# Routed experts in groups of 32 slots, four groups side by side in TensorE's columns

**Trace summary.** One profiled execution on the slowest core, in us unless ns is written; L12 is line 12 of the kernel. 1 busy time (PEld: TensorE's weight loads), 2 busy tenths in 40 slices (PEclk: granted clock), 3 DMA queues, 4 the chain that ended last, 5 costly groups with the idle time before them and its releaser, 6 DMA issues.

```text
span 939.9 us, 14146 instructions
## 1 busy us (share of the span) xinstructions
PE 926.8 (99%) x4983; PEld 762.9 (81%) x4983; DVE 680.8 (72%) x1136; ACT 390.2 (42%) x976; POOL 271.9 (29%) x251
## 2 busy tenths in 40 slices
PE   9999999999999999999999999999999999999997
PEld 7888888888888788888888988989989887775553
DVE  6877889666666854654758787877878877796776
ACT  6334444333233332312655454555545425324342
POOL 1253333434242143002212232222222202125643
PEclk9999999999999999999999999999999999999999
DMA  7657453545455545457948556375562508764438
GB/s 257 219 204 247 140 196 134 185 151 179 158 173 185 181 176 188 154 201 261 328 164 298 191 184 231 112 261 163 193 243 100 183 1 332 280 235 135 143 101 286
DMA packets 66885, 182.20 MB, mean 194 GB/s; under 512 B 7439, under 2 KB 11807, under 8 KB 65280
## 3 DMA queue, kind: packets, MB, share of 16 engines
q1 hardware_dynamic: 61184, 170.00, 51.8%
q0 software_dynamic: 3840, 10.49, 3.5%
q10 hardware_dynamic: 1792, 0.80, 0.3%
HBM read 122.54 MB, written 60.83 MB: 195 GB/s over the span
## 4 chain that ended last, share of the span: by engine, by line
PE 75%; DVE 6%; issue 1%; DMA 1%; POOL 0%; ACT 0%; DVEq 0%
PE ps_job L853 7%; PE ps_job L855 7%; PE ps_job L854 7%; PE ps_attn L1069 6%; PE ps_score L1041 6%; PE ps_attn L1314 4%; PE ps_turn L1055 3%; PE ps_job L1326 2%; PE ps_score L913 1%; PE ps_attn L913 1%; PE ps_attn L915 1%; PE ps_score L915 1%; PE ps_score L914 1%; PE ps_attn L914 1%; PE ps_score L984 1%; PE ps_attn L983 1%
## 5 line engine op out<-in xcount | busy, mean ns | idle before, releaser
L784 POOL TENSOR_TENSOR score_bias<-mask_bias,pos_bias 128x1024 f32<-128x1024 f32 x32 | 76.8, 2400 | 292.4 <-DVE probs L1914 183.2
L1387 ACT ACTIVATE probs<-probs,neg_max 128x128 f32<-128x128 f32 x256 | 99.5, 392 | 95.7 <-DVE neg_max L1917 95.7
L745 POOL TENSOR_TENSOR w_sum<-w_raw 128x256 f32<-128x256 f32 x30 | 23.5, 785 | 175.6 <-PE ps_score L915 75.0
L1069 PE MATMUL ps_attn<-pT,v_s 128*128 128x128 f32 x512 | 62.7, 276 | 0.4 <-ACT pT L1377 0.2
L1041 PE MATMUL ps_score<-kq_s 128*128 128x128 f32 x512 | 62.4, 275 | 0.0
L1069 PEld LDWEIGHTS ps_attn<-pT,v_s 128*128 128x128 f32 x512 | 59.8, 192 | 1.0 <-ACT pT L1377 0.7
L1041 PEld LDWEIGHTS ps_score<-kq_s 128*128 128x128 f32 x512 | 59.8, 192 | 0.2
L1941 DVE TENSOR_TENSOR acc<-ps_job,acc 128x512 f32<-128x512 f32 x56 | 37.9, 686 | 29.7 <-PE ps_job L855 29.7
L1377 ACT ACTIVATE w_hi<-w_raw 128x768 fp32r<-128x768 f32 (+3 forms) x38 | 31.3, 823 | 61.8 <-PE ps_attn L915 27.6
L1377 ACT ACTIVATE w_hi<-w_sum 128x1024 fp32r<-128x1024 f32 x30 | 31.8, 1061 | 56.1 <-POOL w_sum L750 56.1
L1914 DVE TENSOR_TENSOR probs<-ps_score,score_bias 128x512 f32<-128x512 f32 x64 | 43.7, 683 | 15.1 <-PE ps_score L1041 12.5
(11 more groups left out here) (481 smaller groups left out, 2654.2 us busy)
## 6 DMA issues: line engine op xcount, KB each, us to landing
kq<-st SPq DMA_DIRECT2D x32, 1024.0 KB, 4.9
kq_s<-kq SPq DMA_DIRECT2D x64, 512.0 KB, 4.5
v_s<-v_all SPq DMA_DIRECT2D x8, 2048.0 KB, 10.4
w_raw<-wa_dram SPq DMA_DIRECT2D x31, 512.0 KB, 5.7
v_all<-st SPq DMA_DIRECT2D x24, 512.0 KB, 3.7
wo_raw<-wo_dram SPq DMA_DIRECT2D x8, 1024.0 KB, 7.4
ew_s<-ew_dram SPq DMA_DIRECT2D x4, 2048.0 KB, 12.9
v_raw<-wv_dram SPq DMA_DIRECT2D x11, 512.0 KB, 6.5
```

The source lines that it names most:

```text
L784: nc.gpsimd.tensor_tensor(score_bias[:], mask_bias[:], pos_bias[:, i % 2].unsqueeze(1).broadcast_to([P, B, P]), ALU.add).then_inc(bias_rea ...
L1069: last = nc.tensor.matmul(ps_attn[half][:, cols(b)], v_s[g % 2][:, BH * half + b, cols(j)], pT[:, half, cols(b)], start=True, stop=True)
L1387: last = nc.scalar.activation(probs[i % 2][:, half, b], probs[i % 2][:, half, b], ACT.Exp, bias=neg_max[:, i % 2, half, b:b + 1], accum_ou ...
```

**Starting point.**

| what | before |
| --- | --- |
| median of 3 runs (lowest to highest) | 941.36 us (941.08 to 942.44) |
| profiled execution, its span (the time that the page gives for it) | 939.9 us |
| TensorE, VectorE, ScalarE, GpSimd busy | 926.8, 680.8, 390.2, 271.9 us |
| first expert matmul of the loop, start | 849.06 us |
| first matmul of blocks 2, 4, 6, ... | about every 6.6 us |
| one pair of blocks: 16 turns, 2 products with w1 and w2, 2 with w3 (chain of waits) | 1.02, 3.6, 1.72 us |
| hidden rows copied after their turn, VectorE, two blocks | 0.49 us |
| gating product, VectorE, each | 0.29 us |
| copy of 128x1024 float32 by ScalarE, longest of the kernel | 1.06 us |
| DMA share from 922 to 936 us | 0.85 to 1.09 in each 2 us |
| last expert product ends, last addition by VectorE ends | about 929.9, 936.5 us |

**Task.**

```
x = x + tanh(g_xattn) * xattn(layernorm(x), ctx)      # 1,024 tokens of 512
x = x + tanh(g_ffn)   * ffn(layernorm(x))

# ffn: 16 experts, two for each token, all float32
scores = softmax(xt @ router_w + router_b) + router_bias
keep 2 of 4 groups of experts, of those the best 2 experts; gate = their scores
for each expert:  h = silu(xt @ w1 + b1) * (xt @ w2 + b2)     # 512 -> 128
                  y += gate[:, None] * (h @ w3 + b3)          # 128 -> 512
z = silu(xt @ sw1 + sb1) * (xt @ sw2 + sb2) @ sw3 + sb3       # shared expert
```

**Patch.** Each expert's rows are rounded up to 32 slots, and a block of 128 slots has four owners, so that 20 blocks hold the most that can come. The four groups' products go to four 32-column strips of the array. The first strip reads the weights where they lie; the second and third read copies by VectorE, the fourth a copy by ScalarE. The table of all biases in SBUF goes; for every block four DMAs from SyncE write its owners' bias rows, and VectorE adds them in one operation instead of two; their semaphores already stand at 16 from the kernel's first loads.

```diff
-HB = P // 2
+Q = 4
+HB = P // Q
 NHB = (TOP * T + E * (HB - 1)) // HB
-NB = (NHB + 1) // 2
+NB = (NHB + Q - 1) // Q
...
+            def load_bias(b):
+                if b >= BB:
+                    sp.wait_ge(hb_biased, b - BB + 1)
+                for q in range(Q):
+                    e = sp.value_load(owner[0:1, Q * b + q:Q * b + q + 1], min_val=0, max_val=E - 1)
+                    sp.dma_start(bias_b[b % BB][q * HB:(q + 1) * HB, :], eb12[e].partition_broadcast(HB))\
+                      .then_inc(bias_in[b % BB], 16)
+
+            sp.wait_ge(owner_ready, 1)
+            for b in range(NB):
+                load_bias(b)
...
                 for c in range(C):
-                    for half, w in enumerate((ew12_s[:, e, c], w12_b[k][:, c])):
-                        last = nc.tensor.matmul(ps_attn[k][half * HB:(half + 1) * HB, 0:2 * P], xbT[b % 4][:, cols(2 * c + half, HB)],
+                    for q, w in enumerate((ew12_s[:, e, c], *(some[:, c] for some in w12_b[k]))):
+                        last = nc.tensor.matmul(ps_attn[k][q * HB:(q + 1) * HB, 0:2 * P], xbT[b % 4][:, cols(Q * c + q, HB)],
                                                 w, start=(c == 0), stop=(c == C - 1))
                 last.then_inc(hb_psum, 1)
...
+                pe.wait_ge(third_copied, third_w3_count(b))
                 if b >= 2:
                     pe.wait_ge(yb_sbuf, b - 1)
-                for half, w in enumerate((w3_s[:, e], w3_b[k][:])):
-                    last = nc.tensor.matmul(ps_job[k][half * HB:(half + 1) * HB, :], hT_b[k][:, cols(half, HB)], w,
+                for q, w in enumerate((w3_s[:, e], *(some[:] for some in w3_b[k]))):
+                    last = nc.tensor.matmul(ps_job[k][q * HB:(q + 1) * HB, :], hT_b[k][:, cols(q, HB)], w,
                                             start=True, stop=True)
...
+            def third_w12(b, e):
+
+                copy(w12_b[b % 2][2][:], ew12_s[:, e]).then_inc(third_copied, 1)
+
+            def third_w3(b, e):
+
+                copy(w3_b[b % 2][2][:], w3_s[:, e]).then_inc(third_copied, 1)
+
+            def third_owner(b):
+                return act.value_load(owner[0:1, Q * b + Q - 1:Q * b + Q], min_val=0, max_val=E - 1)
+
             take_xbT(0)
+            act.wait_ge(owner_ready, 1)
+            act.wait_ge(ew12_in, 16 * 4)
+            thirds = [third_owner(0), third_owner(1)]
+            third_w12(0, thirds[0])
             take_xbT(1)
+            act.wait_ge(shared_psum, B)
+            third_w12(1, thirds[1])
...
+                        if b + 2 < NB:
+                            thirds.append(third_owner(b + 2))
+                            third_w12(b + 2, thirds[b + 2])
...
+                for b in (j, j + 1):
+                    if b < NB:
+                        third_w3(b, thirds[b])
...
             def copy_w12(b):
-                V.tensor_copy(w12_b[b % 2][:], ew12_s[:, owners[2 * b + 1]]).then_inc(w_copied, 1)
+                for q in range(2):
+                    last = V.tensor_copy(w12_b[b % 2][q][:], ew12_s[:, owners[b][q]])
+                last.then_inc(w_copied, 1)
 
             def copy_w3(b):
-                last = V.tensor_copy(w3_b[b % 2][:], w3_s[:, owners[2 * b + 1]])
+                for q in range(2):
+                    last = V.tensor_copy(w3_b[b % 2][q][:], w3_s[:, owners[b][q]])
                 if b == NB - 1:
                     last.then_inc(w_copied, 1)
...
             dve.wait_ge(owner_ready, 1)
             dve.wait_ge(ew12_in, 16 * 4)
-            owners = [owner_of(0), owner_of(1)]
+            dve.wait_ge(x_rows_in, 16 * B)
+            dve.wait_ge(xT_psum, 1 + B)
+            owners = [owners_of(0)]
             copy_w12(0)
...
             def add_bias(b):
                 k = b % 2
+                dve.wait_ge(bias_in[b % BB], 16 + 16 * Q * (b // BB + 1))
                 dve.wait_ge(hb_psum, b + 1)
-                for half in range(2):
-                    some = slice(half * HB, (half + 1) * HB)
-                    last = V.tensor_tensor(h_b[k][some, :], ps_attn[k][some, 0:2 * P], bias_all[some, owners[2 * b + half]],
-                                           ALU.add)
-                last.then_inc(hb_biased, 1)
+                V.tensor_tensor(h_b[k][:], ps_attn[k][:, 0:2 * P], bias_b[b % BB][:], ALU.add).then_inc(hb_biased, 1)
```

More of the change, by code:

```diff
@@ L55 @@
 YB = 4
+BB = C
 SUMMED = (B - 2, B - 1)
@@ L127, in stores, with third_w12_count, third_w3_count @@
     return 16 * ((s // 2 + 1) if s < KQ else KQ // 2 + 2 * ((s - KQ) // 2 + 1))
+def third_w12_count(b):
+    return b + 1 + max(0, b // 2 - 1) * 2
+def third_w3_count(b):
+    return b + 1 + min(NB, b // 2 * 2 + 4)
 def need(eng, sem, count):
@@ L216, in build @@
         spare = place("spare", [P, NS], F32)
+        owner_f = place("owner_f", [1, Q * NB], F32)
+        block_no = place("block_no", [1, Q * NB], F32)
         gate_f = place("gate_f", [P, TOP * B], F32)
@@ L335, in build @@
         assert (XB - XB_FIRST + YB - 2 + 2) * D + len(SUMMED) * TOP * P <= 2 * SH * T
-        bias_all = place("bias_all", [P, E, 2 * P], F32, at_v)
         y_back = place("y_back", [P, B, TOP, D], F32, at_ctx_hi)
         assert TOP * B * D <= (E // 2) * W12
-        w3_b = [place(f"w3_b{n}", [P, D], F32, at_qk + SH * (2 * W12 + 8) * 4 + n * D * 4) for n in range(2)]
+        at_w3 = at_qk + SH * (2 * W12 + 8) * 4
+        w3_b = [[place(f"w3_b{n}_{q}", [P, D], F32, at) for q, at in enumerate(some)]
+                for n, some in enumerate(((at_w3, at_w3 + D * 4, at_b3 + 2 * D * 4),
+                                          (at_w3 + 2 * D * 4, at_w3 + 3 * D * 4, at_b3 + 3 * D * 4)))]
         cursor = [at_wo]
@@ L376, in build @@
         at_owner = cursor[0]
-        block_no_i = small("block_no_i", [1, 2 * NB], I32)
-        block_no = small("block_no", [1, 2 * NB])
+        block_no_i = small("block_no_i", [1, Q * NB], I32)
         row_no = place("row_no", [P, P], F32, at_row_no)
@@ L385, in build @@
         gates_hi = place("gates_hi", [P, B, 1 + E], F32R, at_sums)
[L386 to L390, removed]
+        ended = place("ended", [1, Q * NB, E], F32, at_rt)
+        assert Q * NB <= 10 * B
+        w12_size = C * 2 * P * 4
+        w12_b = [[place(f"w12_b{n}_{q}", [P, C, 2 * P], F32, at) for q, at in enumerate(some)]
+                 for n, some in enumerate(((at_v, at_v + w12_size, at_rt),
+                                           (at_v + 2 * w12_size, at_v + 3 * w12_size, at_b3)))]
+        bias_b = [place(f"bias_b{n}", [P, 2 * P], F32, at_rt + w12_size + n * 2 * P * 4) for n in range(BB)]
+        assert at_rt + w12_size + BB * 2 * P * 4 <= at_sums
+        owner = place("owner", [1, Q * NB], I32, at_owner)
         round_up_i = small("round_up_i", [1, YB], I32)
@@ L429, in build @@
         first_in, ctx_in = sem("first_in"), [sem(f"ctx_in{c}") for c in range(C)]
+        bias_in = ctx_in
         small_in, wv_last_in, v_in, wo_in = map(sem, ("small_in", "wv_last_in", "v_in", "wo_in"))
@@ L439, in build @@
         xb_in = [sem(f"xb_in{n}") for n in range(XB)]
-        bias_in, x_rows_in = sem("bias_in"), sem("x_rows_in")
+        x_rows_in = sem("x_rows_in")
         y_stored = [sem(f"y_stored{k}") for k in range(YB)]
@@ L482, in build @@
             sem, ("tokens_hot", "token_psum", "token_ready", "gates_known"))
-        h2_done, w_copied = sem("h2_done"), sem("w_copied")
+        h2_done, w_copied, third_copied = map(sem, ("h2_done", "w_copied", "third_copied"))
         sum_psum, sum_done = sem("sum_psum"), sem("sum_done")
@@ L684, in _ @@
                 sp.dma_start(x_row_blocks[t], x2n[:, t]).then_inc(x_rows_in, 16)
-            sp.wait_ge(x_rows_in, 16 * B)
-            sp.wait_ge(xT_psum, 1 + B)
-            sp.dma_start(bias_all[:], eb12.partition_broadcast(P)).then_inc(bias_in, 16)
             sp.wait_ge(h_psum, 4 * SH)
@@ L696, in _ @@
                 sp.dma_start(w3_s[:, some], ew3[some].rearrange("e p d -> p e d")).then_inc(ew3_in, 16)
+            def load_bias(b):
[8 more added lines that the diff above has]
+                load_bias(b)
             sp.wait_ge(stores_known, 1)
-            stored_blocks = [sp.value_load(stores_i[0:1, k:k + 1], min_val=HB, max_val=16 * ((NB + YB - 1) // YB))
+            stored_blocks = [sp.value_load(stores_i[0:1, k:k + 1], min_val=16 * (TOP * T // P // YB), max_val=16 * ((NB + YB - 1) // YB))
                              for k in range(YB)]
@@ L798, in _ @@
             nc.gpsimd.iota(rank_i[:], pattern=[[0, B], [-1, E]], base=E, channel_multiplier=0).then_inc(rank_done, 1)
-            nc.gpsimd.iota(block_no_i[:], pattern=[[1, 2 * NB]], base=0, channel_multiplier=0).then_inc(rank_done, 1)
+            nc.gpsimd.iota(block_no_i[:], pattern=[[1, Q * NB]], base=0, channel_multiplier=0).then_inc(rank_done, 1)
             nc.gpsimd.memset(gates[:, :, 0:1], 1.0).then_inc(rank_done, 1)
             nc.gpsimd.memset(gates3[:], 0.0).then_inc(rank_done, 1)
```

(41 more changed lines are left out.)

**Outcome.** Change in run time: +1.9%.

With the change the kernel takes 959.87 us (median of 4 runs, 958.65 to 961.15); beside it the kernel before took 941.9 us (941.08 to 944.1). The ratio is 1.0191, 95% interval 1.0175 to 1.0207. The profiled execution spans 959.2 us instead of 939.9 us.

The account below looks back on a forecast made before the run. TensorE was taken to limit the old loop, VectorE and ScalarE the changed one. Slower pairs 5.6 us, plus late begin 1.2, minus earlier last block 1.3, minus 0.5, gave +5.0 us: 946.4 us, between 940.5 and 955.

Parts of the forecast that it names:

- the late begin: Start of the routed-expert loop: it begins about 1.2 us later, behind the first third copies.
- What is added falls on the loop's other engines: Routed-expert loop: added work lands outside TensorE; VectorE's 4.8 us per pair become 6.1 us, plus about 1.1 us waiting for SiLU.
- VectorE's and ScalarE's copies: Routed-expert loop: added copies and the SiLU wait make a pair 7.2 to 7.4 us, costing 5.6 us over 8 pairs.
- Four strips of 32 columns run side by side as two of 64 did: TensorE in the routed-expert loop: four 32-column groups overlap like two 64-column ones, so a block keeps its 3.3 us.
- Of the 13 us of TensorE that four dropped blocks save, little lies on the path: Loop end: dropping four blocks saves TensorE about 13 us, little on the path; the end follows the read-back by about 20 us.
- the last block that holds rows: Before the read-back of the experts' results: with less padding the last used block is probably 16, worth 1.3 us.

**Why the prediction was wrong.**

It forecast slower, near 946.4 us (940.5 to 955); the kernel took 959.87 us. The direction held; the sum lacked its largest term, and the term for the late begin was too small.

**The step that failed: "What is added falls on the loop's other engines", and then only VectorE and ScalarE were priced.** The change also moves the biases from a table in SBUF to 80 small DMAs, for each of which SyncE loads the owner into a register and then starts the transfer. In the trace after the change that takes 1.08 us each, one after the other: 4.3 us for a block's four owners, 8.6 us for a pair of blocks, against the 6.6 us that a pair took before; with the starts that come later it is 1.15 us in the mean, 9.2 us for a pair. The first pairs live on rows fetched ahead; from the fourth to the tenth a pair takes 9.3 us, and VectorE stands 13.8 us in front of its bias additions. This is the main cause. With the bias rows fetched once and everything else as in the change the kernel took 945.62 us, 14.25 us less. With all 80 DMAs kept but their addresses fixed in the program, so without the register loads and the arithmetic on them, it took 946.00 us. So it is the serial issue with its register load and address arithmetic, not the bytes or their landing.

The Trainium skill, "DMA: Bandwidth & Descriptors" (section "Issuing engines are not separate DMA queues"), says that the sequencer's time to start a DMA is usually small relative to the DMA itself. This trace does not agree for these small transfers: one start with its load, 1.08 us, is nearly half of the 2.3 us from a start to its landing, and landings overlap while starts do not.

**VectorE's and ScalarE's copies: the mechanism held, in a kernel that no longer waits for biases.** The prediction held that VectorE's added copies, with its wait for a SiLU behind ScalarE's copy, make a pair 7.2 to 7.4 us; with the bias rows fetched once it was 7.1 us from the fourth pair to the tenth, and the kernel was 0.43% slower than before (0.26 to 0.60%), about 4 us where the prediction's sum had 5.0 us. That the two sums come so near is partly luck: in that run the loop began 3.2 us late where 1.2 us was forecast, and from the first pair to the tenth it lost 4.9 us where 5.6 us was forecast for eight pairs. In the change itself the copies cost nothing: with the copies cut to a few elements the kernel took 960.04 us, since VectorE only waited longer for biases (24.5 us). With biases and copies both out of the way the kernel took 939.91 us, 5.7 us less than with the copies kept.

**The late begin was undersized: 1.2 us forecast, 3.1 us measured** at the first bias addition. The forecast named ScalarE's first added copies alone. By the trace, two things add up to 2.9 us. The table of owners grew from 48 to 80 entries, and VectorE's two operations on it went from 0.95 and 0.94 us to 1.48 and 1.47 us, 1.1 us more. And ScalarE's first copy for the fourth strip, with its register loads, stands in front of the second turned block, for which TensorE waited 1.8 us. No run took this apart.

**Four strips of 32 columns run side by side as two of 64 did: right.** The passes of four strips follow each other every 0.21 us, as those of two did. The Trainium skill, "TensorE: Matmul & The Clock Gate" (section "Part 3: Packing small matmuls — row/col tiling"), gives 2.38 times for three column tiles. The trace agrees that column tiles overlap; from two strips to four it shows next to nothing lost, 3.59 us for a pair's 64 products (with biases and copies out of the way) against 3.60 us for 32.

**Of the 13 us of TensorE that four dropped blocks save, little lies on the path: right.** The time from the read-back's start to the end was 20.0 us, against 20.8 us before. Even with biases and copies out of the way the read-back began at 918.34 us instead of 919.15 us, and the kernel gained 0.1% (0.0 to 0.2%). The read-back waits for the last block that holds rows, now block 16 where it was 17, as assumed; the blocks dropped behind it held none, and TensorE spends most of their time, 8.1 us, waiting for the read-back.

**One cost that came with the waiting: the clock.** It was not in the sum. In the tenth pair the products with w1 and w2 took 6.41 us instead of 3.6 us, at a lower granted clock, after a stretch from 922 to 928 us in which TensorE was busy for 2.50 of 6 us; these 2.8 us lie on the chain that ended last, and in the run with the biases fetched once that pair ran at full clock, so they are part of the 14.25 us.

**What to carry to other kernels.**

When a change replaces a table on the chip by transfers whose addresses come from registers, count the starts: number of transfers times the pitch of the issuing queue (1.08 us here), against the loop's period, and before any copy or matmul is priced. Several engines may be slower than the old loop at once; only the slowest shows, so removing the second one (the copies here: with them cut short the kernel still took 960.04 us) moves nothing until the first is gone. And ask what starts the tail: blocks that hold no rows were already hidden behind it, and even with biases and copies out of the way the change won at most 0.2%, its late begin of 3.2 us included.

**What the runs showed of the hardware.**

A DMA start on SyncE took 0.32 us by itself behind a register load and 0.42 us (median) without one, but a start with a register load came every 1.08 us: the load 0.27 us, the address arithmetic 0.15 us, and gaps between them. With fixed addresses 16 starts took 7.43 us, 0.46 us each. That the load and its arithmetic more than double the pitch was not expected.

TensorE's clock fell inside the loop after a stretch in which waiting had left it mostly idle. Windows of the kernel after the change (us, busy of TensorE, its weight loads, VectorE, ScalarE and GpSimd, granted clock, DMA share, GB/s):

```profile
916.00:922.00 6.00, 4.27 (x73) 2.50 (x77) 5.16 (x13) 4.46 (x9) 2.55 (x2) 1.00 0.24 78
922.00:928.00 6.00, 2.50 (x24) 0.72 (x20) 2.56 (x6) 3.55 (x6) 0.00 (x0) 0.86 0.20 68
928.00:934.00 6.00, 6.00 (x68) 2.91 (x64) 3.11 (x9) 1.07 (x3) 2.54 (x2) 0.57 0.36 117
934.00:940.00 6.00, 4.43 (x38) 1.37 (x30) 2.15 (x6) 3.78 (x9) 2.20 (x2) 1.00 0.06 22
```

From 922 to 928 us TensorE was busy for 2.50 of 6 us, and the window after it has a mean of 0.57, mostly the 1.2 GHz level, although TensorE was busy throughout; then the full 2.4 GHz came back. With biases fetched once, every window of the loop from 850 to 920 us shows 1.00.
